# Self-attention that projects tiles of 128 tokens and attends batches of 100, in a transformer decoder layer

## The edit

The self-attention gets a function of its own. Tokens are taken in 25 tiles of 128 across the borders of batches. The transposed q and k of a tile go into a ring of 300 columns (three batches); v goes through SBUF-to-SBUF copies by DMA into rows aligned with batches. A batch attends as soon as the last tile that holds its tokens is there. The order is computed in Python by `self_order`, from estimated costs, and the whole stage is unrolled. x comes as a second input with columns first, so that it isn't transposed on TensorE. q is multiplied with its norm before its transpose (before, the norm was the scale of the exponential), straight from PSUM, as is k. The raw weights of the projections are loaded without a staging ring and lie partly where half of the output weights `Wo` go; that half is loaded in the next stage.

```diff
+SELF_W_AT = OUT_AT + OUT_BYTES // 2 - MODEL_TILES * (HEADS * HEAD_DIM + 2 * MODEL) * 4
...
+    def place(h):
+
+        return (h + HEADS // 2) % HEADS
...
+    def load_first(self, sp):
+        self.load(sp, (0, 1))
+
+    def load_rest(self, sp):
+        self.load(sp, (2, 3))
...
+SELF_BATCHES = 3
+SELF_COLUMNS = SELF_BATCHES * SEQ
...
+def pieces_of(tile):
+
+    at, end = tile * P, (tile + 1) * P
+    while at < end:
+        batch = at // SEQ
+        stop = min(end, (batch + 1) * SEQ)
+        yield at - tile * P, stop - at, batch, at - batch * SEQ
+        at = stop
+
+
+def ring_parts(tile):
+
+    at = tile * P % SELF_COLUMNS
+    first = min(P, SELF_COLUMNS - at)
+    return [(0, first, at)] + ([(first, P - first, 0)] if first < P else [])
+
+
+def last_tile_batch(tile):
+    return ((tile + 1) * P - 1) // SEQ
...
+def self_order():
+
+    TILES = TOKENS // P
+    COST = {"q": 2.78, "k": 2.78, "v": 2.78, "qT": 0.46, "kT": 0.46, "s": 1.06, "pT": 0.37, "pv": 0.57}
+    free = dict.fromkeys(("PE", "ACT", "DVE", "POOL"), 0.0)
...
+    tiles = [("x", 0)]
+    for T in range(TILES):
+        late = [("qT", T - 1, GROUPS - 1)] if T else []
+        tiles += [("k", T)] + late + [("v", T), ("q", T, 0), ("kT", T), ("q", T, 1), ("qT", T, 0)]
+        tiles += [("x", T + 1)] if T + 1 < TILES else []
+        tiles += [("q", T, 2), ("qT", T, 1), ("q", T, 3), ("qT", T, 2)]
+    tiles.append(("qT", TILES - 1, GROUPS - 1))
+    streams = {"tile": tiles, "s": [], "pT": [], "pv": []}
+    for n in range(BATCH * GROUPS):
+        for kind in ("s", "pT", "pv"):
+            streams[kind].append((kind, n // GROUPS, n % GROUPS))
+    kept, queries = [], []
...
+def self_attention(nc, ctx, tag, x_columns, weights, heads_out, consts, sems, prefetch):
...
+            def load_x(T):
+                wait(sp, x_ready, T)
+                sp.dma_start(x_raw[:, :, :], x_columns.rearrange("(t p) s -> p t s", p=P)[:, :, T * P:(T + 1) * P]
+                             ).then_inc(x_in, 16)
...
+            def spread_v(T, batches):
+                for first, rows, b, at in pieces_of(T):
+                    if b in batches:
+                        wait(sp, o_full, GROUPS * (b - SELF_BATCHES + 1))
+                        for tile, kept in ((v_hi, vb_hi), (v_lo, vb_lo)):
+                            sp.dma_start(f32(kept[at:at + rows, b % SELF_BATCHES, :]), f32(tile[first:first + rows, :])
+                                         ).then_inc(v_in[b % SELF_BATCHES], 16)
+
...
+            for n in range(len(blocks) * PARTS):
+                kind, to, at = blocks[n // PARTS]
+                c = n % PARTS * PART
+                sp.dma_start(w_raw[:, :, to + c:to + c + PART], by_rows[kind][:, :, at + c:at + c + PART]
+                             ).then_inc(w_in[n], 16)
+                if n == PARTS * 3:
+                    load_x(1)
...
+        @block.tensor
+        def _(pe):
+            for unit in order:
+                kind = unit[0]
+                if kind in WORK_KINDS:
+                    b, uses = bank(unit)
+                    wait(pe, bank_free[b], uses)
+                    ps = work[b]
+                if kind in PROJECTED:
+                    T = unit[1]
+                    if T == 0:
+                        pe.wait_ge(w_lo_ready, PARTS * block_of[(kind,) + unit[2:]])
+                    pe.wait_ge(x_ready, T + 1)
+                    c0 = {"k": KV0, "v": KV0 + MODEL}[kind] if kind != "q" else unit[2] * GW
+                    for t in range(MODEL_TILES):
+                        last = three_products(pe, ps[:, :], (x_hi[:, T % 2, t, :], x_lo[:, T % 2, t, :]),
+                                              (w_hi[:, t, c0:c0 + GW], w_lo[:, t, c0:c0 + GW]),
+                                              t == 0, t == MODEL_TILES - 1)
+                    last.then_inc(work_full, 1)
+                elif kind in TURNED_KINDS:
+                    source = k_tok[:, :]
+                    if kind == "qT":
+                        source = q_tok[:, q_place[("Q",) + unit[1:]] % 2, :]
+                    wait_freed(pe, (kind[0],) + unit[1:])
+                    for h in range(PER_GROUP):
+                        last = pe.transpose(ps[:, h * P:(h + 1) * P], source[:, h * P:(h + 1) * P], consts.ident[:, :])
+                    last.then_inc(work_full, 1)
+                elif kind == "s":
+                    b, g = unit[1:]
+                    n = unit_no(b, g)
+                    if g == 0:
+                        wait_freed(pe, ("kT", last_tile(b)))
+                        if last_tile(b) > 0:
+                            wait_freed(pe, ("kT", last_tile(b) - 1))
+                    wait_freed(pe, ("qT", last_tile(b), g))
+                    if last_tile(b) > 0:
+                        wait_freed(pe, ("qT", last_tile(b) - 1, g))
+                    wait(pe, e_ready, n - 1)
+                    at = b % SELF_BATCHES * SEQ
+                    cols = slice(at, at + SEQ)
+                    for h in range(PER_GROUP):
+                        last = three_products(pe, scores[n % 2][0:SEQ, h * SEQ:(h + 1) * SEQ],
+                                              (q_hi[:, g, h, cols], q_lo[:, g, h, cols]),
+                                              (k_hi[:, g, cols], k_lo[:, g, cols]), True, True)
+                    last.then_inc(s_full, 1)
+                elif kind == "pT":
+                    n = unit_no(*unit[1:])
+                    pe.wait_ge(p_ready, n + 1)
+                    wait(pe, pT_ready, n)
+                    for h in range(PER_GROUP):
+                        last = pe.transpose(turn[0:SEQ, h * SEQ:(h + 1) * SEQ], p_sb[0:SEQ, n % 2, h, :],
+                                            consts.ident[0:SEQ, 0:SEQ])
+                    last.then_inc(pT_full, 1)
+                elif kind == "pv":
+                    b, g = unit[1:]
+                    n = unit_no(b, g)
+                    if g == 0:
+                        pe.wait_ge(v_in[b % SELF_BATCHES], 16 * v_count(b, last_tile(b)))
+                    pe.wait_ge(pT_ready, n + 1)
+                    wait(pe, o_ready, n)
+                    own = slice(g * P, (g + 1) * P)
+                    three_products(pe, out_ps[:, 0:PER_GROUP * SEQ],
+                                   (vb_hi[0:SEQ, b % SELF_BATCHES, own], vb_lo[0:SEQ, b % SELF_BATCHES, own]),
+                                   (pT_hi[0:SEQ, n % 2, :], pT_lo[0:SEQ, n % 2, :]), True, True).then_inc(o_full, 1)
+
+        def _(act):
...
+                if kind in ("q", "k"):
+                    n = sum_place[unit]
+                    act.wait_ge(work_full, work_place[unit] + 1)
+                    wait(act, shifted_ready, n - 1)
+                    wait(act, sums_ready, n)
+                    for h in range(PER_GROUP):
+                        last = act.activation(square[:, h * P:(h + 1) * P], work[bank(unit)[0]][:, h * P:(h + 1) * P], ACT.Square,
+                                              accum_out=sums[:, n % 2, h:h + 1])
...
+        def _(dve):
...
+                if kind in ("Q", "K"):
+                    product = (kind.lower(),) + unit[1:]
+                    b = bank(product)[0]
+                    n = sum_place[product]
+                    dve.wait_ge(norms_ready, n + 1)
+                    if kind == "Q":
+                        m = q_place[unit]
+                        if m >= 2:
+                            before = next(u for u, place in q_place.items() if place == m - 2)
+                            wait_freed(dve, ("qT",) + before[1:])
+                        kept = q_tok[:, m % 2, :]
+                    else:
+                        if unit[1] > 0:
+                            wait_freed(dve, ("kT", unit[1] - 1))
+                        kept = k_tok[:, :]
+                    dve.tensor_tensor(kept.rearrange("p (h d) -> p h d", h=PER_GROUP),
+                                      work[b][:, :].rearrange("p (h d) -> p h d", h=PER_GROUP),
+                                      norms[:, n % 2, :].unsqueeze(2).to_broadcast([P, PER_GROUP, P]),
+                                      ALU.mult).then_inc(bank_free[b], 1)
...
+        def _(pool):
...
+                if kind == "x":
+                    T = unit[1]
+                    pool.wait_ge(x_hi_ready, T + 1)
+                    pool.tensor_tensor(x_lo[:, T % 2, :, :], x_raw[:, :, :], f32(x_hi[:, T % 2, :, :]),
+                                       ALU.subtract).then_inc(x_ready, 1)
+                elif kind in ("q", "k"):
+                    n = sum_place[unit]
+                    pool.wait_ge(sums_ready, n + 1)
+                    pool.tensor_tensor(shifted[:, n % 2, :], sums[:, n % 2, :], consts.qk_eps[:, 0:PER_GROUP],
+                                       ALU.add).then_inc(shifted_ready, 1)
+                    pool.wait_ge(shifted_ready, n + 1)
+                    if n >= 2:
+                        before = next(u for u, place in sum_place.items() if place == n - 2)
```

(138 more changed lines are left out.)

219 lines of the change are left out of this document (added).

## The program it belongs to

```python
x: (32, 100, 512)                       # 32 batches of 100 tokens
q = einsum('btc,chd->bthd', x, Wq)      # 16 heads of 128
k = einsum('btc,chd->bthd', x, Wk)      # 4 heads, each for 4 query heads
v = einsum('btc,chd->bthd', x, Wv)
q, k = _qk_norm(q), _qk_norm(k)         # a / sqrt(mean(a^2) + eps) over each head
logits = einsum('bqhd,bkhd->bhqk', q, k) / sqrt(128)
attn = softmax(logits)                  # over the 100 tokens of the same batch
x = layernorm(x + einsum('bhqk,bkhd->bqhd', attn, v) @ Wo)
```

## The kernel as it stood

| | before |
|---|---|
| time, median of 3 runs | 3573.81 us (3571.95 to 3574.01) |
| the profiled execution's own time | 3574.74 us |
| its span in the profile | 3572.9 us |
| mean granted clock of TensorE | 0.967 |
| TensorE (PE) busy, whole span | 3305.4 us, 93% |
| ScalarE (ACT) busy | 1943.7 us, 54% |
| VectorE (DVE) busy | 1883.7 us, 53% |
| GpSimd (POOL) busy | 1678.0 us, 47% |
| PE busy from 0 to 920 us | 886.9 us |
| ACT, DVE, POOL busy from 0 to 920 us | 611.1, 344.1, 463.0 us |

### One profiled run, no edit

The page is one execution under the profiler, slowest core; times in us unless marked ns, Lnnn a source line. Parts: engine busy times, 40 slices in busy tenths (PEclk is TensorE's granted clock), DMA queues, the critical chain, the costliest instruction groups (busy, mean ns, idle before and its releaser), DMA issues. The chain is left out here.

```text
span 3572.9 us, 64683 instructions
## 1 busy us (share of the span) xinstructions
PE 3305.4 (93%) x18183; PEld 2729.5 (76%) x18183; DVE 1883.7 (53%) x3536; ACT 1943.7 (54%) x6970; POOL 1678.0 (47%) x1975
## 2 busy tenths in 40 slices
PE   7999999999799999969999999999999989987990
PEld 5777777777678888858888888888888868866880
DVE  4333333333534444436776776777677755544436
ACT  6666666666534434336666666666666632214442
POOL 3454554555222222226676676667667612223442
PEclk9999999999899999989999999999999989988995
DMA  4111111111455454436333333333333255533338
GB/s 141 39 34 37 37 38 38 34 38 33 138 174 152 144 160 147 148 112 170 78 91 77 79 86 84 76 81 87 81 77 78 59 174 124 124 81 110 122 116 302
DMA packets 579238, 357.34 MB, mean 100 GB/s; under 512 B 303674, under 2 KB 535329, under 8 KB 578735
## 3 DMA queue, kind: packets, MB, share of 16 engines
q1 hardware_dynamic: 561134, 312.77, 31.7%
q0 software_dynamic: 10784, 29.95, 2.6%
q10 hardware_dynamic: 7200, 13.11, 1.0%
HBM read 215.95 MB, written 139.79 MB: 100 GB/s over the span
## 5 line engine op out<-in xcount | busy, mean ns | idle before, releaser
L786 POOL TENSOR_TENSOR cross_p<-cross_p,cross_inv_sum 100x722 f32<-100x722 f32 x256 | 356.4, 1392 | 20.1
L53 PE MATMUL cross_work<-cross_w_hi,cross_c_hi 128*128 128x512 f32 (+1 forms) x768 | 315.3, 411 | 21.5 <-DVE cross_w_lo L692 21.5
L645 ACT ACTIVATE cross_p<-cross_p,cross_neg_max 100x361 f32<-100x361 f32 x512 | 300.5, 591 | 58.3 <-DVE cross_neg_max L740 58.3
L783 POOL TENSOR_TENSOR cross_inv_sum<-cross_row_sum,neg_one 100x2 f32<-100x2 f32 x256 | 178.7, 698 | 312.1 <-ACT cross_p L645 312.1
L53 PE MATMUL self_work<-self_w_hi,self_x_hi 128*100 128x512 f32 x768 | 312.0, 406 | 10.2 <-ACT self_w_hi L603 5.8
L55 PE MATMUL self_work<-self_w_hi,self_x_lo 128*100 128x512 f32 x768 | 305.3, 397 | 0.0
L54 PE MATMUL self_work<-self_w_lo,self_x_hi 128*100 128x512 f32 x768 | 304.5, 396 | 0.0
L55 PE MATMUL cross_work<-cross_w_hi,cross_c_lo 128*128 128x512 f32 (+1 forms) x768 | 303.7, 395 | 0.0
L54 PE MATMUL cross_work<-cross_w_lo,cross_c_hi 128*128 128x512 f32 (+1 forms) x768 | 302.3, 394 | 0.0
L748 DVE TENSOR_TENSOR cross_pT_lo<-cross_turn,cross_pT_hi 128x400 fp32r<-128x400 f32 (+1 forms) x384 | 216.3, 570 | 131.5 <-ACT cross_pT_hi L659 122.1
L958 ACT ACTIVATE self_out_square<-self_out_q_tok 128x128 f32<-128x128 f32 x400 | 118.9, 298 | 295.4 <-DVE self_out_q_tok L1099 295.4
(11 more groups left out here) (264 smaller groups left out, 10177.7 us busy)
## 6 DMA issues: line engine op xcount, KB each, us to landing
heads<-self_o SPq DMA_DIRECT2D x128, 200.0 KB, 2.4
self_out_h_raw<-heads SPq DMA_DIRECT2D x100, 256.0 KB, 4.0
queries_hi<-self_out_qT_hi SPq DMA_DIRECT2D x100, 256.0 KB, 2.3
queries_lo<-self_out_qT_lo SPq DMA_DIRECT2D x100, 256.0 KB, 2.8
cross_q_hi<-queries_hi SPq DMA_DIRECT2D x128, 200.0 KB
cross_q_lo<-queries_lo SPq DMA_DIRECT2D x128, 200.0 KB
heads<-cross_o SPq DMA_DIRECT2D x128, 200.0 KB, 2.6
cross_out_h_raw<-heads SPq DMA_DIRECT2D x100, 256.0 KB, 5.6
```

The source lines that it names most:

```text
L53: pe.matmul(out, sh, mh, start=first, stop=False)
L645: last = act.activation(p_sb[0:SEQ, g % P_BUFS, h, :], p_sb[0:SEQ, g % P_BUFS, h, :], ACT.Exp, bias=neg_max[0:SEQ, g % P_BUFS, h:h + 1], a ...
L783: pool.tensor_tensor(inv_sum[0:SEQ, g % P_BUFS, here], row_sum[0:SEQ, g % P_BUFS, here], neg_one[0:SEQ, 0:len(heads)], ALU.pow).then_inc(i ...
L786: pool.tensor_tensor(p_sb[0:SEQ, g % P_BUFS, here, :], p_sb[0:SEQ, g % P_BUFS, here, :], inv_sum[0:SEQ, g % P_BUFS, here].unsqueeze(2).to_ ...
```

## Expected

TensorE was taken to bound the self-attention stage: 892 us falling to 752 saves 140, and 16 us are given back, so 3574 - 140 + 16 = 3450 us, with 3415 to 3495 holding it 8 times in 10.

## Measured

The edit saved 4.2% of the run time.

The kernel after takes 3423.18 us (median of 4 runs, 3421.13 to 3424.69) against 3573.91 us before (4 runs): a ratio of 0.9578, with a 95% interval of 0.9561 to 0.9594, or 151 us less. The profiled execution took 3421.13 us and spans 3419.4 us.

What follows compares the result with a forecast made beforehand.

Steps and rivals of the forecast that it cites:

- The bound: Self-attention stage: TensorE bounds it, busy for 345 of 350 us at full clock; ScalarE, VectorE and GpSimd stay below the matmuls.
- The pace of a projection: Self-attention projections: one starts every 0.23 us with 100 tokens, and the same pace was expected for 128.
- The sum for the dense part: Self-attention on TensorE: 25 x 19.6 + 32 x 8.2 = 752 us, 140 us less than 892.
- The 20 transposes of q and k in a tile: New self-attention tiles: 20 transposes at an estimated 0.15 us each for 128 columns, from 0.13 us before.
- The work that stays with each batch: Self-attention work still done once per batch: 8.2 us in each of 32 batches, as before.
- The 72 projections: Self-attention projections of one tile: 16.6 us on TensorE, taken unchanged from a batch before.
- What was given back: Losses set against the 140 us saved in self-attention: 6 + 4 + 6 us, 16 us in all.
- Waits for held banks and for the copies of v: Self-attention's fixed order: now and then waits for a bank held through squares, power and multiplication, or DMA-copied values; 6 us.
- The counter-case: Self-attention tiles: banks held until the norm is applied stall TensorE over 5.6 us per tile, near 3595 us; slower: 0.04.
- The late half of the output weights: Stage after self-attention: half of the output weights lands only there, costing 4 us.
- The end of the stage: End of self-attention: last two batches need the last tile, eight score groups end in a ScalarE, GpSimd, VectorE chain; 6 us.
- The start: First 60 us: some 27 us lost before, and the loss stays, since all weights still have to come in.

## Afterwards

### Why the prediction was right, and where its terms were off

The forecast was 3450 us (3415 to 3495) and faster; measured were 3423 us, 151 us less instead of 124.

**Main cause.** The self-attention is bound by TensorE, and a projection costs nearly the same whether its stationary tile holds 100 or 128 tokens (the 72 of a tile take 17.0 and 17.2 us). So 25 tiles instead of 32 batches save seven passes of projections and transposes of q and k. With the new stage kept and its tiles narrowed to 100 tokens, the kernel takes 0.9855 of the time before instead of 0.9578: the packing alone is worth 99 of the 151 us.

**The bound: right.** TensorE was busy for 345.3 of 350 us before and 349.9 after. Four transposes of x put back into each tile cost about 10 us, near the 8.9 us that they occupy on TensorE: what is taken from this engine in this stage comes off the time.

**The pace of a projection: right.** It was expected to stay at 0.23 us for 128 tokens, and did (starts at 299.94 and 300.17 us in the timeline after). The weight load before each matmul grew from a median of 165 to 188 ns and stays shorter than the 230 ns between starts. The Trainium skill (TensorE: Matmul & The Clock Gate, "LDWEIGHTS (loading the stationary operand)") has a load take as many ns as the stationary operand has columns, divided by 1.2: an estimate of 83 ns for 100 columns and 107 ns for 128. The trace agrees with the step between them (23 ns) and not with the loads themselves, 165 and 188 ns. The Trainium skill (TensorE: Matmul & The Clock Gate, "Back-to-back issue gap") gives about 216 ns for an isolated matmul of 512 moving columns at full clock, and about 131 ns for one in a stream of weight loads and matmuls. Here 230 ns lie between starts in such a stream, and the measurement decides.

**The sum for the dense part: mis-sized.** It was put at 752 us and measures 723. Three of its terms were off, not all the same way:
- The 20 transposes of q and k in a tile were charged 0.15 us each and take 0.096: 27 us too much. The 0.15 was scaled up from 0.13 us of busy time before. That 0.13 holds the latency of the last transpose of a group. Inside a group they started every 0.086 us before and start every 0.109 us now, and a projection follows the last one after 0.03 us.
- The work that stays with each batch was charged 8.2 us, what it took before, and takes 7.67: 17 us too much. In part these were waits: before, TensorE idled for 7.7 of 600 us, always ahead of the transposes of the probabilities; after, for 0.1.
- The 72 projections were charged 16.6 us and take 17.17, as the first of each twelve is followed only after 0.31 us: 14 us too little. This error hid a third of the two others.

**What was given back: 16 us forecast, about 15 found, but elsewhere.**
- Waits for held banks and for the copies of v, 6 us: none. TensorE is busy for 300.0 of 300 us from 400 to 700 us. The counter-case, a stall of 5.6 us in every tile that eats the gain, didn't come up at all. (By the forecast's own terms it would have ended at 3574 - 140 + 16 + 140 = 3590 us, not 3595.)
- The late half of the output weights, 4 us: 2.2 us. From the first to the last product that stage takes 600.6 us instead of 598.4. That the late half is what costs them wasn't tried.
- The end of the stage, 6 us: 17 us. From the last projection to the first product of the next stage, the kernel before takes 24 us for 7 us of work at the paces of the dense part and loses 17.6; the kernel after takes 50 us for 15 us of work and loses 34.7. About 9 us of either are the wait just ahead of the next stage (8.9 and 9.1 us). Behind the last projection come seven groups of scores, 5.3 us apart on average, where there were two. Two things make that period: the next scores are done before this group's transposes, so that TensorE stands idle for 1.5 us until ScalarE and VectorE have split them, and TensorE, after its first gaps, is granted 0.50 of its clock. With the order of that end changed alone, the period fell to 3.7 us and the next stage began 7 us earlier. What is left, 27 us lost against 17.6 before, goes with matmuls at half clock, 3.7 us of them where the dense pace gives 1.9; no run had that end at full clock.
- The start was to keep its loss. Of the first 60 us, 26 were lost before and 22 after, when each matmul that ran is counted at the pace of its kind: 5 us were gained that the forecast put at nothing.

So the 27 us by which the forecast was too high are, within a few us, the 29 us of the dense part. That the parts given back came out near the forecast is luck: 6 us of waits didn't come, and the end cost 11 us more. (The two profiled executions differ by 153.5 us, the medians by 151.)

**What remains open.** The new stage with tiles of 100 is 52 us faster than before. Unrolling the old stage gives 8 of them, and the missing transposes of x some 10. The other 35 or so are read from the timelines, not tried. From start to start, a transpose of q takes 0.076 us instead of 0.123 (24 us in 32 batches), one of k 0.071 instead of 0.112 (5 us), a score 0.087 instead of 0.094 (10 us) and a product with v 0.184 instead of 0.204 (8 us), and the start loses 5 us less; a part of that is what unrolling gave. The transposes themselves are no faster: inside a group they start every 0.086 us in both. What differs is what follows them. In the new stage, from 100 to 700 us, it is always a projection, 0.03 us after the last transpose of q; in the old order it is, for half of the groups, the transposes of the probabilities, after 0.49 us, or scores, after 0.19 us. That points to the computed order. The norm taken out of the exponential and the extra banks were not separated from it.

### What to carry to other kernels

When the profile shows TensorE full and its matmuls paced by the moving columns, count the columns that the stationary tile fills: 100 of 128 leaves 22% of every projection unused. Here 7 of 32 passes, 115 us of TensorE's time, came back as 99 us, even at the price of a ring, copies by DMA and a more complex stage. Size such a gain by the distances between starts, inside a group and behind its last matmul separately: busy time includes latency for short matmuls, and an average hides what the order puts behind them. Then look at the end of the stage: what was hidden behind the projections of the next batch stands bare there, in an order made for a full pipeline.

### What the runs showed of the hardware

- The granted clock fell to 0.50 at the end of the new stage after short gaps. TensorE had run at 1.00 and was busy for 5.00 of 5 us up to 730; then it idled for 1.40 us up to 732.36 and for 0.38 us up to 733.64. The stretches around them, in the kernel after (the clock is the third number from the end):

```profile
730.00:732.00 2.00, 0.96 (x10) 0.72 (x9) 0.32 (x1) 2.00 (x13) 1.53 (x3) 1.00 0.00 0
732.00:734.00 2.00, 1.26 (x5) 0.83 (x6) 1.46 (x3) 0.64 (x2) 1.51 (x2) 0.71 0.00 0
734.00:736.00 2.00, 2.00 (x15) 2.00 (x13) 0.58 (x1) 0.50 (x1) 0.00 (x0) 0.50 0.39 102
```

- It did not rise again in the changed end, where TensorE was busy for 5.00 of 5 us and then 14.59 of 17 us at 0.50 with scores, products with v and transposes. It rose in the next stage, with matmuls of 512 columns back to back.
- Transposes on TensorE, inside a group of four at full clock, start every 0.086 us with 100 tokens and every 0.109 us with 128 (1.27 times, for 1.28 times the tokens). A projection of 512 moving columns starts every 0.23 us with either.
- The unrolled stage added no cost that shows: the two queues that carry instructions moved 2.31 MB instead of 1.50 and took 0.3% of the DMA engines' span instead of 0.1%, and TensorE was idle for 0.1 of 600 us.
